# A gated delta rule as a triangular solve: four experts with summed decays, or two token slots with decays step by step in blocks of columns

**Profile.** One profiled execution on the slowest core, in us unless ns is written; L12 is line 12 of the kernel. 1 busy time (PEld: TensorE's weight loads), 2 busy tenths in 40 slices (PEclk: granted clock), 3 DMA queues, 4 the chain that ended last, 5 costly groups with the idle time before them and its releaser, 6 DMA issues.

```text
span 665.7 us, 14638 instructions
## 1 busy us (share of the span) xinstructions
PE 488.1 (73%) x5848; PEld 331.3 (50%) x5848; DVE 540.7 (81%) x1413; ACT 328.1 (49%) x572; POOL 393.9 (59%) x601
## 2 busy tenths in 40 slices
PE   5896592898749978799574599764099877089668
PEld 3765471855325745557331287332059533068438
DVE  5967657163499994499999999999999999999343
ACT  5233526694457645475646226755133676115370
POOL 2643005200088688028896988898988889988000
PEclk9889585697679995699686699776589977589688
DMA  9500000000800073421701001000100000000003
GB/s 190 174 1 0 1 0 1 1 2 14 179 0 0 4 128 127 85 47 66 129 2 63 1 0 49 17 1 1 64 1 0 2 1 2 0 1 0 3 2 122
DMA packets 41284, 24.73 MB, mean 37 GB/s; under 512 B 33664, under 2 KB 39168, under 8 KB 40192
## 3 DMA queue, kind: packets, MB, share of 16 engines
q1 hardware_dynamic: 41216, 23.80, 14.7%
HBM read 13.37 MB, written 10.42 MB: 36 GB/s over the span
## 4 chain that ended last, share of the span: by engine, by line
DVE 47%; PE 30%; ACT 8%; POOL 7%; issue 3%; DMA 1%; SPq 1%; DVEq 0%; POOLq 0%; ACTq 0%
DVE psum L1286 9%; DVE arena L1281 8%; PE psum L518 7%; DVE arena L1274 6%; DVE psum L1283 6%; PE psum L571 4%; PE psum L530 4%; PE psum L536 3%; POOL arena L954 2%; POOL arena L952 2%; PE psum L626 2%; DVE psum L1255 2%; PE psum L393 2%; PE psum L508 2%; DVE arena L1325 1%
## 5 line engine op out<-in xcount | busy, mean ns | idle before, releaser
L954 POOL TENSOR_TENSOR arena<-arena 128x30 f32<-128x30 f32 (+14 forms) x240 | 127.6, 532 | 18.8
L952 POOL TENSOR_TENSOR arena<-arena 128x30 f32<-128x30 f32 (+14 forms) x240 | 117.1, 488 | 18.3
L1286 DVE TENSOR_TENSOR psum<-psum,arena 128x336 f32<-128x336 f32 (+27 forms) x232 | 110.4, 476 | 0.0
L1281 DVE TENSOR_TENSOR arena<-psum,arena 128x336 f32<-128x336 f32 (+27 forms) x232 | 108.6, 468 | 0.0
L1283 DVE TENSOR_TENSOR psum<-psum,arena 128x162 f32<-128x162 f32 (+13 forms) x240 | 88.2, 367 | 0.3
L1274 DVE TENSOR_TENSOR arena<-psum,arena 128x162 f32<-128x162 f32 (+13 forms) x240 | 86.2, 359 | 1.7
L571 PE MATMUL psum<-keep,arena 128*128 128x512 f32 x128 | 75.0, 752 | 16.0 <-ACT arena L814 16.0
L937 POOL TENSOR_TENSOR arena<-arena 128x512 f32<-128x512 f32 x16 | 30.4, 1902 | 94.6 <-ACT arena L823 78.4
L518 PE MATMUL psum<-hnT,keep 128*128 128x512 f32 x128 | 63.3, 643 | 4.6 <-ACT s L779 4.6
L626 PEld LDWEIGHTS psum<-keep,gbuf 128*128 128x128 f32 x248 | 58.3, 310 | 14.9 <-DVE gbuf L1346 6.0
L626 PE MATMUL psum<-keep,gbuf 128*128 128x128 f32 x248 | 56.0, 376 | 5.1 <-DVE gbuf L1346 5.1
(11 more groups left out here) (218 smaller groups left out, 1012.1 us busy)
## 6 DMA issues: line engine op xcount, KB each, us to landing
scratch<-s SPq DMA_DIRECT2D x32, 256.0 KB, 5.3
arena<-scratch SPq DMA_DIRECT2D x7, 1024.0 KB, 4.8
keep<-in_late_dram SPq DMA_DIRECT2D x1, 2309.0 KB, 9.8
arena<-in_xT_dram SPq DMA_DIRECT2D x3, 672.0 KB
out_dram<-h SPq DMA_DIRECT2D x7, 256.0 KB, 2.0
arena<-in_early_dram SPq DMA_DIRECT2D x1, 896.0 KB, 4.7
arena<-in_xT_dram SPq DMA_DIRECT2D x1, 588.0 KB
out_dram<-h SPq DMA_DIRECT2D x1, 192.0 KB, 1.9
```

The lines of the kernel that those rows point to most:

```text
L952: tt(p, ar(C30 + 32 * r + r + 1, (0, r), (1, m)), ar(A30 + r + 1, (32, r), (0, m)), ALU.mult).then_inc(mul3, 1)
L954: tt(o, o, p, ALU.subtract).then_inc(sub3, 1)
L1281: tt(plow, column, ar(a0 + fold(0, r), (S, 3), (32, cut), (0, m)), ALU.mult).then_inc(low_mul, 1)
L1286: tt(low, low, plow, ALU.subtract).then_inc(low_sub, 1)
```

**Timings so far.**

| what | value |
|---|---|
| time, median of 3 | 666.71 us (664.24 to 666.93) |
| the profiled execution: its time, its span | 667.49 us, 665.7 us |
| VectorE busy | 540.7 us (81%) |
| GpSimd busy | 393.9 us (59%) |
| TensorE matmul busy | 488.1 us (73%) |
| ScalarE busy | 328.1 us (49%) |
| VectorE busy from 250 to 300 us | 31.7 of 50 us |
| VectorE busy from 350 to 600 us | 248.0 of 250 us |
| GpSimd busy from 350 to 600 us | 219.7 of 250 us |
| solve on VectorE (L1274, L1281, L1283, L1286), 944 instructions | 393.4 us |
| solve on GpSimd (L952, L954), 480 instructions | 244.7 us |

**Task.**

```python
w_full = zeros.at[..., sel].set(rw)          # two of four experts per token
m = w_full > 0
q, k = _l2norm(_silu(h @ Wq)), _l2norm(_silu(h @ Wk))
v, beta = _silu(h @ Wv), sigmoid(h @ Wb)
g = -exp(A_log) * softplus(h @ Wa + dt_bias)
beta_e = beta[None] * m[..., None]
g_e = where(m[..., None], g[None], 0.0)      # an expert decays only at its tokens
def step(S, x):                              # for every expert, batch and head
    S = S * exp(gt)
    kv = einsum('bhk,ebhkv->ebhv', kt, S)
    delta = (vt - kv) * bt
    S = S + kt * delta
    ot = einsum('bhk,ebhkv->ebhv', qt * scale, S)
    return S, ot
core = einsum('ble,eblhv->blhv', w_full, o)  # then norm, gate, Wo
```

**Patch.** Each token now has two slots, its two chosen experts. A column of the solve is a key token s, its rows are the later tokens t with both slots (58 numbers for 29 rows); masks tell where the two tokens share an expert. Decays are applied step by step, by products with exp(g) where the expert holds the token, instead of by a sum from a table on TensorE. Columns are taken in blocks of four (the last one of five) from the end; inside a block each head has its own narrow instructions, outside it one instruction takes both heads. The columns (GA) lie in SBUF, the products in PSUM. GpSimd solves the last two rows (tokens 29 and 30) for both heads. There are four solves instead of eight, and TensorE's `decays` phase with its 64 matmuls is gone. Scores of a pair go out in four groups of eight batch rows and come into the arena by eight transfers, pieces of 64 numbers each.

```diff
+BLOCKS = [(25, 4), (21, 4), (17, 4), (13, 4), (9, 4), (5, 4), (0, 5)]
+UPPER = 4
+ROWS = 29
@@ TensorE
-            def decays(n):
-                ...
-                for e in range(E):
-                    last = nc.tensor.transpose(psum[:, 3, e * B:(e + 1) * B], LG[:, e].rearrange("p k t -> p (k t)"), late_("eye"))
-                ...
-                for table, e in DECAYS:
-                    mm(psum[:, bank(), :], LGT[:, e, :], late_(table), start=True, stop=True).then_inc(bank_filled, 1)
@@ ScalarE
+            def scored(c, part):
+                ...
+                a, n, q = (13, 16, 13) if part else (0, 13, 0)
+                for hh in range(2):
+                    f(ar(GA0 + 1682 * hh + 58 * a + 2 * q, (58, n), (2, ROWS - q), (1, 2)),
+                      ar(KQS0 + 2048 * hh + 64 * a + 33 + q, (64, n), (1, ROWS - q), (0, 2)), ACT.Copy).then_inc(g_made, 1)
+            def decays(c, part):
+                ...
+                for at, place in ((ST0, STEP_AT), (PA0, PAST_AT)):
+                    a, z = (0, place[UPPER]) if part else (place[UPPER], place[-1])
+                    x = ar(at + a, (place[-1], 2), (1, z - a))
+                    f(x, x, ACT.Exp).then_inc(decays_made, 1)
@@ GpSimd
-                    tt(p, ar(C30 + 32 * r + r + 1, (0, r), (1, m)), ar(A30 + r + 1, (32, r), (0, m)), ALU.mult).then_inc(mul3, 1)
-                    pool.wait_ge(mul3, 30 * n + k + 1)
-                    tt(o, o, p, ALU.subtract).then_inc(sub3, 1)
+                for r in range(T - 1, -1, -1):
+                    v = ar(G30 + 8 * r, (1, 8))
+                    link(tt(v, v, ar(W30 + 8 * r, (1, 8)), ALU.mult))
+                    if r == 0:
+                        break
+                    below = ar(G30, (8, r), (1, 8))
+                    link(tt(ar(P30, (8, r), (4, 2), (1, 4)), ar(G30 + 8 * r, (0, r), (4, 2), (1, 4)),
+                            ar(KK0[c % 2] + 32 * r, (1, r), (992, 2), (0, 4)), ALU.mult))
+                    link(tt(below, below, ar(P30, (8, r), (1, 8)), ALU.add))
+                    link(tt(below, below, ar(D30[c % 2] + 8 * r, (0, r), (1, 8)), ALU.mult))
@@ VectorE, once a step of each head before (top and low parts), now once a pair
-                    tt(ptop, column, ar(a0 + fold(cut, r), (S, 3), (fold_step(cut), r - cut), (0, m)), ALU.mult).then_inc(top_mul, 1)
-                    ...
-                    tt(top, top, ptop, ALU.subtract).then_inc(top_sub, 1)
+                for b, (a, n) in enumerate(BLOCKS):
+                    w = 2 * (ROWS - a)
+                    ...
+                    for r in range(a + n - 1, a - 1, -1):
+                        mask = ar(M0 + MASK_AT[b] + (r - a) * w, (1, w))
+                        for hh in range(2):
+                            after(hh)
+                            done(hh, stt(col(hh, r), col(hh, r), bk[:, c % 2, hh, r:r + 1], mask, ALU.mult, ALU.mult))
+                        for s in range(r - 1, a - 1, -1):
+                            for hh in range(2):
+                                if s == r - 1:
+                                    after(hh)
+                                k0 = KK0[c % 2] + 992 * hh + 32 * r + s
+                                done(hh, stt(col(hh, s), col(hh, r), arena[:, k0:k0 + 1], col(hh, s), ALU.mult, ALU.add))
+                        if r > a:
+                            for hh in range(2):
+                                after(hh)
+                                x = col(hh, a, r - a)
+                                done(hh, tt(x, x, ar(ST0 + STEP_AT[-1] * hh + STEP_AT[b] + (r - a - 1) * w, (0, r - a), (1, w)), ALU.mult))
+                    ...
+                    left = ar(GA0 + 2 * a, (1682, 2), (58, a), (1, w))
+                    ...
+                        both(tt(left, left, ar(PA0 + PAST_AT[b] + (n - 1) * w, (PAST_AT[-1], 2), (0, a), (1, w)), ALU.mult))
+                    ...
+                    def product(k):
+                        both(tt(ps(2 * S * (k % 2), (S, 2), (w, a), (1, w)), ar(VD0 + k * w, (240, 2), (0, a), (1, w)),
+                                ar(KK0[c % 2] + 32 * (a + k), (992, 2), (1, a), (0, w)), ALU.mult))
+                    if a:
+                        ...
+                        product(n - 1)
+                        for k in range(n - 1, -1, -1):
+                            if k:
+                                dve.wait_ge(both_step, both_of[0] - (k == n - 1))
+                                product(k - 1)
+                            dve.wait_ge(both_step, both_of[0] - (k > 0))
+                            both(tt(left, left, ps(2 * S * (k % 2), (S, 2), (w, a), (1, w)), ALU.add))
+                    ...
+                    if b == 0:
+                        sums(c, 0)
+                    if c + 1 < NC:
+                        if b == (4, 1, 3)[c]:
+                            norms(c + 1)
+                        if b == (5, 3, 5)[c]:
+                            coefs(c + 1)
+                        if b == 5:
+                            sums(c + 1, 1)
```

More of the change, by code:

```diff
@@ L123, in shape_constants @@
     c["same"] = same
[L124 to L139, removed]
+    k, q = np.meshgrid(np.arange(5), np.arange(10) // 2, indexing="ij")
+    causal = np.broadcast_to((q >= k).reshape(1, -1), (128, 50))
+    tables = (head2, causal, np.ones((128, 1)))
     assert [v.shape[1] for v in tables] == [n for _, n in BESIDE_HEAD2]
@@ L213, in room @@
             return taken[0] - n
[L215 to L221, removed]
+        KQS0, KK0, GA0 = room(2 * 2048), [room(2 * 992) for n in range(2)], room(2 * ROWS * 2 * ROWS)
+        M0, ST0, PA0 = room(MASK_AT[-1]), room(2 * STEP_AT[-1]), room(2 * PAST_AT[-1])
+        CT0 = room(2 * TP * TP)
+        M30, D30, W30 = room(4 * T), [room(8 * T) for n in range(2)], room(8 * T)
+        G30, P30 = room(8 * T), room(8 * T)
+        VD0 = room(480)
         def ar(offset, *dims):
@@ L351, in _ @@
+            for g in range(4):
+                scores_out(1, g)
             scores_in(1)
-            scores_out(1)
+            for g in range(4):
+                scores_out(2, g)
             scores_in(2)
+            for g in range(4):
+                scores_out(3, g)
             scores_in(3)
[L355 to L360, removed]
             for i in range(NG):
@@ L538, in score, with scores @@
                 last.then_inc(bank_filled, 2)
-            def scores(c):
-                done = project_qk(c, 0)
-                for g in range(4):
+            def scores(c, part=None):
+                a, z = (0, 4) if part is None else (2 * part, 2 * part + 2)
+                done = project_qk(c, a)
+                for g in range(a, z):
                     ready = done
-                    if g < 3:
+                    if g + 1 < z:
                         done = project_qk(c, g + 1)
@@ L770, in score, with scores @@
             def score(c, g):
[L771 to L775, removed]
+                n = 4 * (c - 1) + g
+                if n == 0:
+                    act.wait_ge(turned, 4)
+                if n >= 2:
+                    act.wait_ge(s1_out[g % 2], 32 * (n // 2))
                 o = filled(2)
-                f(S1[:, :, 8 * g:8 * g + 8, :, 1:TP].rearrange("p h b w x -> p h (b w) x"),
+                to = S1R[:, g % 2] if c else S1[:, :, 8 * g:8 * g + 8]
+                f(to[:, :, :, :, 1:TP].rearrange("p h b w x -> p h (b w) x"),
                   psum[:, o:o + 2, 0:16 * T].rearrange("p h (n x) -> p h n x", x=T), ACT.Copy)
-                f(S1[:, :, 8 * g:8 * g + 8, 1, 0], psum[:, o, 16 * T:16 * T + 16].rearrange("p (b h) -> p h b", h=2),
+                f(to[:, :, :, 1, 0], psum[:, o, 16 * T:16 * T + 16].rearrange("p (b h) -> p h b", h=2),
                   ACT.Copy).then_inc(bank_free, 2)
[L782 to L785, removed]
+            def scores(c, part=None):
+                a, z = (0, 4) if part is None else (2 * part, 2 * part + 2)
+                project_qk(c, a)
+                for g in range(a, z):
+                    if g + 1 < z:
                         project_qk(c, g + 1)
@@ L859, in _ @@
             scores(0)
+            decays3(0)
             norms(0)
-            decays(0)
+            decays(0, 1)
+            scored(0, 1)
+            scored(0, 0)
+            scores(1)
+            decays(0, 0)
+            scores(2, 0)
             gates(0)
             norms(1)
-            decays(1)
-            scores(1)
-            scores(2)
-            norms(2)
-            decays(2)
-            scores(3)
+            scores(2, 1)
+            scored(1, 1)
+            decays3(1)
+            decays(1, 1)
+            scored(1, 0)
             for c in range(1, NC):
-                norms(2 * c + 1)
+                if c == 2:
+                    scores(3, 1)
                 core(c - 1, 0)
-                decays(2 * c + 1)
+                decays(c, 0)
                 core(c - 1, 1)
-                if c + 1 < NC:
-                    norms(2 * c + 2)
```

(212 more changed lines are left out.)

341 lines of the change are left out of this document (149 added, 192 removed).

**Outcome.** Change in run time: +8.9%.

The changed kernel takes 725.86 us (median, 723.38 to 727.73) against 666.78 us before: ratio 1.0894, 95% interval 1.0845 to 1.0942, 59 us slower.

The account below looks back on a forecast made before the run. VectorE was taken to bound the kernel throughout the solve. Four pairs at 131 us (94 + 12 + 25) make 524 us instead of 440, +84 us, with start and tail unchanged: 751 us, range 690 to 815.

Parts of the forecast that it names:

- the base of the sum: VectorE's work for a pair of heads in the new solve without waiting on GpSimd: 106 us, as in the old one.
- the 288 instructions of a pair without hold-up: New solve on VectorE: 54 wide and 234 narrow instructions, 147 ns each plus 1.06 ns an element, 94 us.
- what lies around them: Running sums, norms, coefficients and two transposes of a pair in the new solve: about 12 us.
- The fewer elements buy nothing by themselves: VectorE's solve: 48,800 elements a pair instead of 59,500 still need 106 us, what the old takes when not waiting.
- Such instructions suffer beside GpSimd: VectorE instructions reading and writing SBUF alone slow down while GpSimd works; about 0.55 of them hit, 25 us a pair.
- The wide term: Slowing of SBUF block products on VectorE beside GpSimd: 19,600 elements x 0.69 ns x 0.55 = 7 us a pair.
- The narrow term: Slowing of narrow SBUF instructions on VectorE beside GpSimd: 220 x 0.15 us x 0.55 = 18 us a pair.
- GpSimd stays behind VectorE: In the new solve GpSimd needs some 95 us a pair, less than VectorE.
- Start and tail as before: The time before and after the solve was to stay unchanged.
- The way to the other side: Narrow SBUF instructions slip into GpSimd's gaps: 4 x 106 us, mid-kernel wait gone, about 652 us; faster given 0.10.

**Why the prediction was right, and which term was mis-sized.**

The forecast was 751 us with a range of 690 to 815, and the time is 725.86 us: slower, as said, with 59 us instead of 84. The mechanism is the one that was forecast. That the number came so close is in part luck: the base of the sum was too high and the hold-up too low, and the two errors partly cancel. The main mis-sized term is the 288 instructions of a pair without hold-up, 94 us in the forecast and 83 by the trace.

**The main cause holds.** The changed kernel is slower because most instructions of its VectorE solve take both inputs from SBUF and are held up beside a busy GpSimd. Without GpSimd's steps of the solve the changed kernel takes 653.35 us (one run) and the old one 656.55 us, which is the same within 0.5%; with them they take 726 and 667 us. So the steps of GpSimd cost the new solve 72.5 us and the old one 10 us, and the whole loss of 59 us lies in that difference. The other direction shows it as well. When only the places of the old kernel's operands are changed, columns to SBUF and products to PSUM, it becomes 90 us slower (756.61 us, one run). With one input of the new kernel's multiply-adds and block products in PSUM, 30 us come back (695.94 us).

**How the sum for a pair of heads compares.** The forecast was 94 us for the 288 instructions of the solve, 12 us for what lies around them and 25 us of hold-up, 131 us; the pair took 125 us (499 us for four). The trace of the changed kernel gives an estimate of the parts. For each VectorE instruction take the time from its start to the start of the next one, and as its undisturbed time the mean of the same line and width where GpSimd did nothing meanwhile.

| per pair, us | forecast | estimate from the trace |
|---|---|---|
| the 288 instructions, undisturbed | 94 | 83 |
| what lies around them, with the idle time | 12 | 12 |
| hold-up of narrow instructions | 18 | 24 |
| hold-up of wide ones | 7 | 2 |
| hold-up of running sums and norms | not counted | 3 |

**"The fewer elements buy nothing by themselves" is not borne out.** This step priced an instruction at 147 ns plus 1.06 ns an element, from durations that the profile shows. A narrow multiply-add with 34 elements on average would be 183 ns by that; undisturbed, the next one starts 166 ns after it. A wide product would be 839 ns, and the next instruction starts 755 ns after it. Adding up durations counts overlap: with GpSimd idle a multiply-add of 48 elements shows 261 ns, while the next one starts 180 ns after it. By the Trainium skill's page "Perfetto Trace Analysis", "Optimizing Scalar/DVE Operations", the write-acknowledgement half of a profiled latency overlaps with the next instruction; the trace agrees that there is such an overlap, 80 ns of 261 here. By the same estimate 46 us of hold-up by GpSimd's other work are left in the run without its steps. So the undisturbed new solve would be about 95 us a pair. The old one, with about 22 us of hold-up in its 440 us, would be about 104 us. No run took all of GpSimd's work away, so this stays an estimate. The old solve's idle time was 23 us, where the forecast had some 18.

**"Such instructions suffer beside GpSimd": right, and in all somewhat more than forecast,** 118 us or 30 a pair by the estimate, against 25. A count from mean durations, made before the experiments, gave about 98 us. What was mis-sized is the split. The wide term, 0.69 ns for each element of those that are hit, was too large: the wide products took 928 ns, 89 ns above the 839 ns of their 653 elements, where 0.69 ns an element would be 450 ns for each one that is hit. The narrow term, 0.15 us for 0.55 of 220 instructions, was too small, and what it left out (running sums, norms) adds 3 us. The rate of 0.69 ns an element came from one product of 1,536 elements. These rows of the old kernel (start us, us in all) show what held it:

```profile
297.38 1.75 DVE L1248 TENSOR_TENSOR arena<-arena 128x1536 f32<-128x1536 f32 x1
299.05 2.84 DVE L1255 TENSOR_TENSOR psum<-arena 128x1536 f32<-128x1536 f32 x1
```

```profile
297.54 2.72 POOL L937 TENSOR_TENSOR arena<-arena 128x512 f32<-128x512 f32 x1 [6.62 <-DVE arena L1312]
```

The first product of VectorE starts 0.16 us ahead of GpSimd's and takes 1.75 us, as long as it does alone. GpSimd's takes 2.72 us, where one that came first took 1.27. VectorE's second product then starts while GpSimd's runs, and takes 2.84 instead of 1.77 us, about the 1.2 us that GpSimd's still has to go. So a hold-up is set by the rest of GpSimd's instruction, not by an element count: 16 elements waited 1.2 us beside a gating instruction of 1.25 us.

The Trainium skill, page "SBUF — State Buffer", section "SBUF: two separate sides", calls the pair of SBUF ports that VectorE and GpSimd share "an exclusive lock, not a bandwidth split": whoever starts first keeps it for its whole instruction, and on VectorE's side instructions with two SBUF inputs or in a two-port mode need it. The rows just shown, the four-for-four timeline, the unharmed instructions with an input in PSUM and the slower GpSimd in the old kernel with SBUF columns agree with it. The two-port modes no run here tests.

**"GpSimd stays behind VectorE": right.** It was busy for 76 to 96 us of each pair (forecast: some 95), and VectorE never waited for it in the solve.

**"Start and tail as before": right.** The solve begins at 178 instead of 181 us and 45 us follow its end in both kernels.

**The way to the other side** was that the narrow instructions slip into GpSimd's gaps, for about 652 us. They don't: the multiply-adds took 366 ns in the mean, and 240 ns with one input in PSUM. That the run with GpSimd's steps taken away lands at 653 us does not bear out that sum. It still holds some 46 us of hold-up, which the too high count of 106 us a pair happens to cover.

What stays open is the exact share of GpSimd's remaining work (gates, logs, keys) in the new solve: no run took that away, and the 46 us are an estimate.

**What to carry to other kernels.**

Before a working buffer moves from PSUM to SBUF, look at which engine works beside VectorE. A multiply-add with one input in PSUM ran at full speed beside GpSimd (240 ns); with all of them in SBUF it took 1.5 times as long (366 ns). A result written to PSUM did not help. Size such a term by the length and number of the other engine's instructions, not by elements; many narrow instructions are hit hardest, since each can wait for a whole foreign one. And judge a new algorithm with the disturbance taken away as well: without GpSimd's steps both kernels are equal, and without any hold-up the new one would by the estimate be some 35 us ahead. So the place of the operands decided, and the algorithm may still be worth having.

**What the runs showed of the hardware.**

- The hold-up comes from inputs in SBUF beside a working GpSimd, not from SBUF itself. With the old kernel's columns in SBUF the same product of 162 elements took 321 ns where GpSimd did nothing and 604 ns in the mean of the 16 that ran beside it. Not every instruction is open to it: the old kernel's transposes of 992 elements from SBUF took 2.01 us alone and 2.02 to 2.06 us beside GpSimd's steps.
- Freed instructions make the others wait longer: when 472 instructions of the new solve got an input in PSUM, those that stayed rose from 344 to 396 and from 296 to 357 ns. Of 46 + 17 = 63 us saved on the 472, 26 us came back on the others. Only part of the sum of the single gains is to be had.
- The hold-up goes both ways: with the old kernel's columns in SBUF GpSimd's steps grew by 22% (532 to 650 ns, 489 to 597 ns).
- A multiply-add with a scalar from SBUF costs some 60 ns more than a plain product of the same width: 261 ns and 200 ns for 48 elements with GpSimd idle.
